# A wavelet convolution on one core: the channel loop written out, seven slots for X, loads moved ahead of stores, and ScalarE's and VectorE's order changed

## The chip, the cores and the metric

The kernel runs on one core of a Trainium2 chip. The metric is the device time of that core in microseconds (us), lower is better.

## The reference

`x` is 8 x 96 x 224 x 224 in float32. It is normalised in 32 groups of three channels, goes through a depthwise 5x5 convolution and a three-level Haar wavelet branch with its own 5x5 convolutions, and the sum is added to `x`.

```python
def conv(x):                       # x = group norm of the input
    cur = x
    for i in range(3):
        co = haar2d(cur)           # 2x2 sums and differences, times 0.5
        cur = co[:, :, 0]
        level_coeffs.append(dwconv(co, wconv_w[i]) * wscale[i])
    next_ll = 0
    for i in reversed(range(3)):
        next_ll = ihaar2d(level_coeffs[i] with its first part + next_ll)
    return dwconv(x, base_w) * base_scale + base_b + next_ll
return x + conv(group_norm(x, 32 groups))
```

## The kernel before

All 8 images of one channel are one tile: 112 partitions (14 row blocks of 16 rows x 8 images) by 16 x 224 values. The work runs channel by channel, 96 **periods**, and all five engines are written out by hand, each with its own order, joined by semaphores. `X` holds six channels in six slots; slot `k % 6` is loaded in four parts (`load_part`, L199), its result is added in place and stored from there in four parts (`store_part`, L204).

What each engine does in the period of channel k:

- **TensorE (PE)**: the convolution at full resolution for channel k in five column blocks (`own`, `outer`, `inner`, all L650, into the PSUM banks `O`), with weights from the tile `TW0`; the Haar step to level 1 (`haar_1`, L663) and to level 2 (`haar_2`, L676); the convolutions of levels 2 and 1 (`level_2`, `own_1`, and `outer_1`, which runs in the next period; also L650, into the banks `A`); and between them the transposes of channel k+1 in seven groups (`transposes`, L643). The transposes of groups 0 and 1 use the banks `S0` and `S1`, which `haar_1` has just filled, and so wait for `h1_low`.
- **ScalarE (ACT)**: `n1_out` of the channel before (L371, waits for `outer_1`), `normalise` of channel k+1 in three pieces (L356), the high halves in float16 of what PE left in `S` (`high_t` L332, `high_1` L338, `high_2` L343), `n2_out` (L363), and in every third period a square root (L377).
- **VectorE (DVE)**: the low halves (`low_t` L521, `low_1` L528, `low_2` L534), the addition of the finished blocks to X (`final`, L544), and the statistics of channel k+4 in eight pieces (`chan_stats`, L480). In a period with k % 3 == 1, called fresh here, the mean and variance of the next group follow (L491 to L516), with two small matmuls (L623); ScalarE's next `normalise` waits for their last step (`gn_ready`).
- **GpSimd (POOL)**: adds level 2 to level 1 (`n1_add`, L296) and level 1 to X (`x_add`, L309) for channel k-1.
- **SyncE (SP)** issues every transfer: the weights of channel k+1 (`load_tw`, L214 and L220), then by turns a part of the store of channel k-1 and a part of the load of channel k+5. Channel k+5 goes into the slot that channel k-1 leaves, so a part of its load waits for the store of the same part (`stored[q]`).

The periods stand in a **turn** of six. The first and the last turn are written out, the 14 between are a hardware loop on each engine (`Fori`), so each engine jumps back 13 times. Ahead of the loop, DVE builds the banded weights of all channels (L431 to L460), spreads them into the tiles `EA` and `EB` (L474), and SP writes those to three tables in DRAM (L244 to L248), from which each period's `load_tw` reads. POOL clears `EB` (it lies in X's slots 3 to 5), TW and the halves' tiles first (L283 to L289).

Of the kernel before, what the change touches and what calls it, by code (L numbers as in the profile page):

```python
# [11 lines left out]
def build(nc, x, base_w, base_b, base_scale, wconv_w, wscale, ident_c, avg_c, haar0_c, haar1_c, out):  # L12
    f32 = mybir.dt.float32
    f16 = mybir.dt.float16
# [4 lines left out]
    GC = 3  # L19
# [8 lines left out]
    SLOTS = 6  # L28
    TURNS = C // SLOTS
# [7 lines left out]
    EDGE = 2 * 48  # L37
    PXE = PX + 2 * EDGE

# [9 lines left out]
    with ctx:  # L49
# [8 lines left out]
        XH = sb("XH", [128, 2, 4 * NG, MCOL], f16)  # L58
        XL = sb("XL", [128, 2, 4 * NG, MCOL], f16)
# [23 lines left out]
        EA = sb("EA", [C, 32 * PX], f16)  # L83
# [14 lines left out]
        EB = X[0:C, 3:6, :].rearrange("p s n -> p (s n)").bitcast(f16)[:, 0:32 * PXE]  # L98
# [11 lines left out]
        spread = [sem(f"spread{lv}") for lv in range(LV)]  # L110
        table_in = [sem(f"table_in{lv}") for lv in range(LV)]
# [34 lines left out]
        def at(per, i, k, const=0):  # L146

            return i * (per * SLOTS) + (per * k + const)

        def wait(eng, s, value):  # L150
            if not isinstance(value, int) or value > 0:
                eng.wait_ge(s, value)

        def first_of(i, k):
            return isinstance(i, int) and i * SLOTS + k <= 0

        def past_end(i, k):
            return isinstance(i, int) and i * SLOTS + k >= C

        def group_of(i, k):  # L160
            return i * 2 + (k // GC)
# [4 lines left out]
        def pair(k, v):  # L166
            return (UNITS * k + v) % 2
# [7 lines left out]
        def _(sp):  # L175
            def held(value):
                return value if isinstance(value, int) else sp.compute_val(value)

            def held_address(elements, size):
                place = held(elements)  # L180
                held(place * size)
                return place

            def wait_held(s, value):
                value = held(value)
                if not isinstance(value, int) or value > 0:
                    sp.wait_ge(s, value)

# [3 lines left out]
            def x_place(i, k):  # L192
                return held_address((i * SLOTS + k) * (H * W), 4)

            def load_part(i, k, q, place):
                s = k % SLOTS

                wait_held(stored[q], (i * SLOTS + k - SLOTS + 1) * 16)
                sp.dma_start(X[0:P, s, q * PART:(q + 1) * PART], plane(x, place, q)).then_inc(x_in[s], 16)  # L199

            def store_part(i, k, q, place):
                s = k % SLOTS
                wait_held(xadd_done, at(PARTS, i, k, q + 1))
                sp.dma_start(plane(out, place, q), X[0:P, s, q * PART:(q + 1) * PART]).then_inc(stored[q], 16)  # L204

            def load_tw(i, k):
                b = k % 2
                place = [held_address((i * SLOTS + k) * (32 * n), 2) for n in (PX, PXE)]


                wait_held(o_done, at(UNITS, i, k, -UNITS))
# [10 lines left out]
                wait_held(l2_done, at(1, i, k, -1))  # L222
                for half in range(2):
                    half_tile(TW2, 2, half, 0)
                wait_held(l1_done, at(1, i, k, -1))
# [14 lines left out]
            for k in range(GC):  # L240
                for q in range(PARTS):
                    load_part(0, k, q, x_place(0, k))
# [8 lines left out]
            sp.wait_ge(pads_clear, 9)  # L251
            load_tw(0, 0)
            for k in range(GC, SLOTS):
                for q in range(PARTS):
                    load_part(0, k, q, x_place(0, k))


            def turn(i):
                for k in range(SLOTS):
                    if not past_end(i, k + 1):  # L260
                        load_tw(i, k + 1)
                    store = not first_of(i, k)
                    load = store and not past_end(i, k + 5)
                    out_place = x_place(i, k - 1) if store else 0
                    in_place = x_place(i, k + 5) if load else 0
                    for q in range(PARTS + 1):
                        if store and q < PARTS:
                            store_part(i, k - 1, q, out_place)
                        if load and q > 0:
                            load_part(i, k + 5, q - 1, in_place)  # L270

            turn(0)
            with sp.Fori(1, TURNS - 1) as i:
                turn(i)
            turn(TURNS - 1)
            for q in range(PARTS):
                store_part(TURNS, -1, q, x_place(TURNS, -1))
# [4 lines left out]
        def _(pool):  # L282
            nc.gpsimd.memset(X[0:C, 3:6, :], 0.0).then_inc(edges_clear, 1)  # L283
            for t in (TW0, TW1, TW2):
                nc.gpsimd.memset(t[:, :, :], 0.0).then_inc(pads_clear, 1)
            for t in (XH, XL):
                nc.gpsimd.memset(t[:, :, :, :], 0.0).then_inc(pads_clear, 1)
            for t in (XH1, XL1, XH2, XL2):
                nc.gpsimd.memset(t[:, :, :], 0.0).then_inc(pads_clear, 1)  # L289

            def n1_add(i, k):
                wait(pool, n1_evac, at(1, i, k, 1))
# [6 lines left out]
            def x_add(i, k):  # L299
                wait(pool, n1_ready, at(1, i, k, 1))  # L300
                wait(pool, fin, at(UNITS, i, k, UNITS))
                for q in range(PARTS):
                    v = X[0:P, k % SLOTS, q * PART:(q + 1) * PART].rearrange(
# [8 lines left out]
            def turn(i):  # L312
                for k in range(SLOTS):
                    if not first_of(i, k):
                        n1_add(i, k - 1)
                        x_add(i, k - 1)

            turn(0)
            with pool.Fori(1, TURNS - 1) as i:
                turn(i)  # L320
            turn(TURNS - 1)
            n1_add(TURNS, -1)
            x_add(TURNS, -1)

        @block.scalar
        def _(act):
            nc.scalar.memzero(ZP[:, :, :, :, :]).then_inc(pads_clear, 1)

            def high_t(i, k, g):
                wait(act, t_full, at(NG, i, k, g + 1))  # L330
                src = s_bank(g)[:, 0:4 * P].rearrange("p (j m) -> p j m", m=P)
                nc.scalar.activation(XH[:, k % 2, 4 * g:4 * g + 4, SHIFT:SHIFT + P], src, ACT.Copy).then_inc(t_high, 1)  # L332

            def high_1(i, k, h):
                n = 4 if h == 0 else NG - 4
                wait(act, h1_full, at(2, i, k, h + 1))
# [3 lines left out]
            def high_2(i, k):  # L340
# [42 lines left out]
            for n in range(3):  # L383
                normalise(0, 0, n)
# [502 lines left out]
```

## Time and profile before

| | us |
|---|---|
| median of 3 runs (lowest, highest) | 2127.27 (2124.82, 2127.78) |
| the profiled execution, its own time | 2123.19 |
| its span, first to last instruction | 2121.4 |
| PE busy in it | 1842.7 (87%) |
| DVE / ACT / POOL busy | 1512.7 / 967.1 / 993.9 |
| mean DMA rate | 173 GB/s |

Times are those of one profiled execution, counted from its first instruction. "Busy" is the time in which an engine had an instruction in work. The ends of matmuls are modelled by the profiler, so the distance between the starts of two matmuls is the safer reading. "issue" as a releaser means that nothing the profile shows was waited for.

### The profile page before, as it was taken

The page shows a single profiled execution, that of the slowest core. Times are in us where ns is not written, and L with a number is a line of the kernel's source. Part 1 is how long each engine was busy: PE and PEld are TensorE (multiplying, and loading weights), DVE is VectorE, ACT ScalarE, POOL GpSimd, SP SyncE. Part 2 cuts the span into 40 slices and gives each one's busy share as a digit, 9 for nine tenths or more (in the row PEclk, how much of TensorE's full clock was granted, in tenths as well). Part 3 has the DMA queues.
Part 4 walks back from the last instruction along what each step waited for, and adds up shares of the span by engine and source line. Part 5 has one row for each costly group of instructions (what it writes and reads, how often), then busy time and mean ns, then how long its engine had stood idle before and what let it go on. Part 6 is the DMA issues. An engine that isn't in the chain of part 4 may idle for free.

```text
span 2121.4 us, 99805 instructions
## 1 busy us (share of the span) xinstructions
PE 1842.7 (87%) x41696; PEld 1675.0 (79%) x41696; DVE 1512.7 (71%) x3294; ACT 967.1 (46%) x1669; POOL 993.9 (47%) x974
## 2 busy tenths in 40 slices
PE   0289998989989899897989989899898989989996
PEld 0178887878878788787878878788787878878886
DVE  9387876767767678676777767678676868767763
ACT  1244454545545445454545545444454545545542
POOL 5034553535444445353535444445353535545445
PEclk9999999999999999999999999999999999999998
DMA  6556666665656566565665656566565666666643
GB/s 178 173 153 192 186 179 175 180 190 159 190 157 187 153 190 180 165 176 161 182 188 156 195 152 186 159 190 179 170 188 161 188 175 173 180 174 178 189 124 100
DMA packets 148219, 366.59 MB, mean 173 GB/s; under 512 B 24608, under 2 KB 61472, under 8 KB 147488
## 3 DMA queue, kind: packets, MB, share of 16 engines
q1 hardware_dynamic: 147776, 360.00, 59.5%
q8 instruction: 361, 5.91, 1.2%
q14 instruction: 82, 0.67, 0.1%
HBM read 194.56 MB, written 165.35 MB: 170 GB/s over the span
## 4 chain that ended last, share of the span: by engine, by line
PE 49%; issue 15%; DVE 13%; DMA 11%; POOL 6%; ACT 3%; SPq 3%; ACTq 0%; DVEq 0%; POOLq 0%
PE O L650 27%; PE A L650 10%; PE S L643 9%; DMA out<-X 7%; POOL X L309 4%; DVE X L544 3%; DVE ST L480 3%; DMA X<-in_x 2%; DMA table<-X 2%; DVE XL L521 2%; POOL N L296 2%; DVE XL L528 1%; ACT XH L338 1%; ACT N L371 1%; SPq L199 1%
## 5 line engine op out<-in xcount | busy, mean ns | idle before, releaser
L650 PE MATMUL O<-TW,XH 64*128 64x96 f16 (+3 forms) x16128 | 1084.5, 218 | 74.7 <-issue 56.9
L650 PEld LDWEIGHTS O<-TW,XH 64*128 64x128 f16 (+1 forms) x16128 | 790.7, 96 | 159.3 <-issue 123.6
L650 PE MATMUL O<-TW,XL 64*128 64x96 f16 (+3 forms) x8064 | 839.8, 218 | 47.5 <-issue 47.5
L309 POOL TENSOR_TENSOR X<-X,N 112x448 f32<-112x448 f32 x768 | 769.6, 1043 | 14.3 <-POOL N L296 13.4
L296 POOL TENSOR_TENSOR N<-N 112x448 f32<-112x448 f32 x192 | 194.9, 1036 | 1108.3 <-ACT N L371 1108.3
L650 PEld LDWEIGHTS O<-TW,XL 64*128 64x128 f16 (+1 forms) x8064 | 527.5, 96 | 51.0 <-issue 50.7
L544 DVE SCALAR_TENSOR_TENSOR X<-O,X 112x448 f32<-112x448 f32 (+2 forms) x960 | 509.2, 572 | 43.3 <-PE O L650 39.2
L332 ACT ACTIVATE XH<-S 128x448 f16<-128x448 f32 x672 | 335.0, 543 | 364.1 <-PE S L643 289.7
L480 DVE BATCH_NORM_STATS2 ST<-X 112x6 f32<-112x448 f32 x768 | 438.1, 614 | 33.4 <-DMA X<-in_x 33.1
L521 DVE TENSOR_TENSOR XL<-S,XH 128x448 f16<-128x448 f32 x672 | 393.8, 618 | 76.1 <-ACT XH L332 67.8
L643 PE MATMUL S<-ident,XN 112*128 112x112 f32 x2688 | 341.3, 265 | 78.9 <-DVE XL L528 58.3
L650 PE MATMUL A<-TW,XH 64*128 64x80 f16 (+5 forms) x8256 | 405.7, 201 | 1.3 <-issue 1.3
L356 ACT ACTIVATE XN<-X,NB,RG 112x1024 f32<-112x1024 f32 (+1 forms) x288 | 398.6, 1385 | 2.0 <-DVE SQ L516 1.3
L528 DVE TENSOR_TENSOR XL<-S,XH 128x448 f16<-128x448 f32 x192 | 99.7, 561 | 394.0 <-ACT XH L338 394.0
L650 PE MATMUL A<-TW,XL 64*128 64x96 f16 (+6 forms) x4128 | 375.7, 201 | 0.0
L643 PEld LDWEIGHTS S<-ident,XN 112*128 112x128 f32 x2688 | 270.7, 142 | 109.1 <-DVE XL L528 59.9
L650 PEld LDWEIGHTS A<-TW,XH 64*128 64x128 f16 (+1 forms) x8256 | 348.8, 98 | 1.0 <-issue 0.9
L650 PEld LDWEIGHTS A<-TW,XL 64*128 64x128 f16 (+1 forms) x4128 | 253.6, 97 | 0.7 <-issue 0.7
L371 ACT ACTIVATE N<-A 112x448 f32<-112x448 f32 x192 | 93.9, 541 | 239.6 <-PE A L650 239.6
L363 ACT ACTIVATE N<-A,bias 112x112 f32<-112x112 f32 x192 | 57.6, 351 | 316.0 <-PE A L650 316.0
L338 ACT ACTIVATE XH<-S 128x448 f16<-128x448 f32 x192 | 84.7, 498 | 18.5 <-PE S L663 18.5
L343 ACT ACTIVATE XH<-S 128x224 f16<-128x224 f32 x96 | 34.3, 358 | 121.5 <-PE S L676 121.5
(56 smaller groups left out, 505.3 us busy)
## 6 DMA issues: line engine op xcount, KB each, us to landing
X<-in_x SPq DMA_DIRECT2D x384, 392.0 KB
out<-X SPq DMA_DIRECT2D x384, 392.0 KB
TW<-table SPq DMA_DIRECT2D x384, 72.0 KB
TW<-table SPq DMA_DIRECT2D x384, 30.0 KB
table<-X SPq DMA_DIRECT2D x2, 4032.0 KB, 20.1
table<-EA SPq DMA_DIRECT2D x1, 2880.0 KB, 15.6
XN<-in_wconv_w SPq DMA_DIRECT2D x1, 112.5 KB, 2.2
ident<-in_ident SPq DMA_DIRECT2D x1, 49.0 KB, 1.8
```

What stands on the lines that cost most here:

```text
L296: op = nc.gpsimd.tensor_tensor(v[:, :, a, :, :], v[:, :, a, :, :], n, ALU.add)
L309: op = nc.gpsimd.tensor_tensor(v[:, :, a, :, :], v[:, :, a, :, :], n, ALU.add)
L332: nc.scalar.activation(XH[:, k % 2, 4 * g:4 * g + 4, SHIFT:SHIFT + P], src, ACT.Copy).then_inc(t_high, 1)
L338: nc.scalar.activation(XH1[:, 4 * h:4 * h + n, SHIFT:SHIFT + P], src, ACT.Copy).then_inc(h1_high, 1)
L356: nc.scalar.activation(dst, src, ACT.Identity, scale=RG[0:P, 0:1], bias=NB[0:P, 0:1]).then_inc(norm_done, 1)
L371: op = nc.scalar.activation(N1[0:P, b * 4 * HC:(b + 1) * 4 * HC], A[b][0:P, 0:4 * HC], ACT.Copy, scale=0.5 / (S_X * S_W))
L480: op = nc.vector.bn_stats(ST[0:P, 8 * (k % GC) + c, :], X[0:P, k % SLOTS, c * PIECE:(c + 1) * PIECE])
L521: return nc.vector.tensor_tensor(XL[:, k % 2, 4 * g:4 * g + 4, SHIFT:SHIFT + P], src, XH[:, k % 2, 4 * g:4 * g + 4, SHIFT:SHIFT + P], ALU. ...
L528: nc.vector.tensor_tensor(XL1[:, 4 * h:4 * h + n, SHIFT:SHIFT + P], src, XH1[:, 4 * h:4 * h + n, SHIFT:SHIFT + P], ALU.subtract).then_inc( ...
L544: op = nc.vector.scalar_tensor_tensor(t, bank_view(O[pair(k, v)][b], 8, e1 - e0)[0:P], 1.0 / (S_X * S_W), t, ALU.mult, ALU.add)
L643: op = nc.tensor.transpose(bank[:, n * P:(n + 1) * P], XN[0:P, at_n:at_n + 128], ident[:, :])
L650: op = nc.tensor.matmul(bank, lhs, rhs, start=not begun[0], stop=True, skip_group_check=True)
```

## The change

- The loop over turns is gone: each engine's 96 periods stand one after the other, and semaphore values and addresses are constants.
- X has seven slots. A load of channel ch+5 waits for the store of channel ch-2, not ch-1. SP issues the four loads at the head of the period, the first two between the weight loads, and the four stores behind them. The room comes from `EA`, which now lies in the tiles of XH and XL.
- ACT: `high_1` stands ahead of `n1_out`, and `normalise(ch+1, 1)` behind `high_t` 0 and 1.
- DVE: the first two of the eight statistics of channel ch+4 stand ahead of `low_1`. Channel 3's and 4's statistics stand at the end of period 0.
- Initial zeros: POOL has none left. ACT clears ZP, only the edges of `EB`, the TW tiles and the small halves, and of XH and XL only the border columns, once table 0 is out.
- Tables: table 1 is spread first, then 0, then 2; each goes out as rows 0 to 15 and then the rest, and the first weight loads wait for the first rows alone. Four channels are loaded ahead, not three.

```diff
-    SLOTS = 6
-    TURNS = C // SLOTS
+    SLOTS = 7
+    FIRST = 16
-        XH = sb("XH", [128, 2, 4 * NG, MCOL], f16)
-        XL = sb("XL", [128, 2, 4 * NG, MCOL], f16)
+        XHL = sb("XHL", [128, 2, 2, 4 * NG, MCOL], f16)
+        XH, XL = XHL[:, 0, :, :, :], XHL[:, 1, :, :, :]
-        EA = sb("EA", [C, 32 * PX], f16)
+        EA = XHL[0:C, :, :, :, :].rearrange("p a b n m -> p (a b n m)")[:, 0:32 * PX]
...
-            sp.wait_ge(spread[0], 1)
-            sp.dma_start(table[0].ap(), EA[:, :]).then_inc(table_in[0], 16)
-            sp.wait_ge(spread[1], 1)
-            sp.dma_start(table[1].ap(), EB).then_inc(table_in[1], 16)
-            sp.wait_ge(spread[2], 1)
-            sp.dma_start(table[2].ap(), EB).then_inc(table_in[2], 16)
+            for lv, tile in ((1, EB), (0, EA), (2, EB)):
+                sp.wait_ge(spread[lv], 1)
+                for c0, c1, s in ((0, FIRST, table_first), (FIRST, C, table_in)):
+                    sp.dma_start(table[lv].ap()[c0:c1, :], tile[c0:c1, :]).then_inc(s[lv], 16)
+            sp.wait_ge(pads_clear, 8)
+            for lv in range(LV):
+                sp.wait_ge(table_first[lv], 16)
+            load_tw(0)
+
             for lv in range(LV):
                 sp.wait_ge(table_in[lv], 16)
...
-            turn(0)
-            with sp.Fori(1, TURNS - 1) as i:
-                turn(i)
-            turn(TURNS - 1)
+            for ch in range(C):
+                parts = iter(range(PARTS) if not past_end(ch + 5) else ())
+
+                def next_load():
+                    for q in parts:
+                        load_part(ch + 5, q, x_place(ch + 5))
+                        break
+
+                if not past_end(ch + 1):
+                    load_tw(ch + 1, next_load)
+                for q in range(PARTS):
+                    next_load()
+                if ch > 0:
+                    for q in range(PARTS):
+                        store_part(ch - 1, q, x_place(ch - 1))
...
-            nc.gpsimd.memset(X[0:C, 3:6, :], 0.0).then_inc(edges_clear, 1)
-            for t in (TW0, TW1, TW2):
-                nc.gpsimd.memset(t[:, :, :], 0.0).then_inc(pads_clear, 1)
-            for t in (XH, XL):
-                nc.gpsimd.memset(t[:, :, :, :], 0.0).then_inc(pads_clear, 1)
-            for t in (XH1, XL1, XH2, XL2):
-                nc.gpsimd.memset(t[:, :, :], 0.0).then_inc(pads_clear, 1)
...
             nc.scalar.memzero(ZP[:, :, :, :, :]).then_inc(pads_clear, 1)
+            edges = EB.rearrange("c (e n) -> c e n", n=PXE)
+            for e0 in (0, EDGE + PX):
+                nc.scalar.memzero(edges[:, :, e0:e0 + EDGE]).then_inc(edges_clear, 1)
+            for t in (TW0, TW1, TW2):
+                nc.scalar.memzero(t[:, :, :]).then_inc(pads_clear, 1)
+            for t in (XH1, XL1, XH2, XL2):
+                nc.scalar.memzero(t[:, :, :]).then_inc(pads_clear, 1)
...
+            act.wait_ge(table_first[0], 16)
+            act.wait_ge(table_in[0], 16)
+            for t in (XH, XL):
+                for m0, m1 in ((0, SHIFT), (SHIFT + P, MCOL)):
+                    nc.scalar.memzero(t[:, :, :, m0:m1].rearrange("p b n m -> p (b n) m")).then_inc(pads_clear, 1)
+            act.wait_ge(pads_clear, 12)
...
-                    if not first_of(i, k):
-                        n1_out(i, k - 1)
-                    if more:
-                        normalise(i, k + 1, 0)
-                    for h in range(2):
-                        high_1(i, k, h)
+                if more:
+                    normalise(ch + 1, 0)
+                for h in range(2):
+                    high_1(ch, h)
+                if ch > 0:
+                    n1_out(ch - 1)
...
-            dve.wait_ge(pads_clear, 10)
+            dve.wait_ge(pads_clear, 1)
...
+            dve.wait_ge(edges_clear, 2)
+            spread_table(1, EB)
             spread_table(0, EA)
-            dve.wait_ge(edges_clear, 1)
-            spread_table(1, EB)
...
-            chan_stats(0, 3, 0, 8)
...
+                stats = ch > 0 and not past_end(ch + 4)
+                if stats:
+                    chan_stats(ch + 4, 0, 2)
+                for h in range(2):
+                    low_1(ch, h)
...
+                if ch == 0:
+
+                    chan_stats(3, 0, 8)
+                    chan_stats(4, 0, 8)
```

How instructions stand on ACT in the period behind a fresh one, before (the name N is N1 and N2, XH also XH1 and XH2):

```order
65 L377 ACTIVATE SQ<-SQ 112x1
66 L371 ACTIVATE N<-A 112x448 x2
67 L356 ACTIVATE XN<-X,NB,RG 112x1024
68 L338 ACTIVATE XH<-S 128x4x112
69 L338 ACTIVATE XH<-S 128x3x112
70 L356 ACTIVATE XN<-X,NB,RG 112x1024
71 L332 ACTIVATE XH<-S 128x4x112 x2
72 L343 ACTIVATE XH<-S 128x2x112
```

and in the changed kernel, in an ordinary period (XHL is XH and XL in one tile):

```order
77 L339 ACTIVATE XN<-X,NB,RG 112x1024
78 L321 ACTIVATE XH<-S 128x4x112
79 L321 ACTIVATE XH<-S 128x3x112
80 L354 ACTIVATE N<-A 112x448 x2
81 L315 ACTIVATE XHL<-S 128x4x112 x2
82 L339 ACTIVATE XN<-X,NB,RG 112x1024
83 L326 ACTIVATE XH<-S 128x2x112
```

The two N instructions moved from ahead of the first normalising piece to behind the Haar halves, and the second normalising piece behind the two transposed groups. On DVE, from `final` of block 0 on, before:

```order
108 L544 SCALAR_TENSOR_TENSOR X<-O,X 112x8x52 x2
109 L521 TENSOR_TENSOR XL<-S,XH 128x4x112 x2
110 L480 BN_STATS ST<-X 112x6 x2
111 L534 TENSOR_TENSOR XL<-S,XH 128x2x112
112 L480 BN_STATS ST<-X 112x6
113 L544 SCALAR_TENSOR_TENSOR X<-O,X 112x8x56 x2
```

and in the changed kernel, from the end of one period into the next:

```order
84 L505 TENSOR_TENSOR XHL<-S,XHL 128x4x112 x3
85 L464 BN_STATS ST<-X 112x6 x2
86 L512 TENSOR_TENSOR XL<-S,XH 128x4x112
87 L512 TENSOR_TENSOR XL<-S,XH 128x3x112
88 L528 SCALAR_TENSOR_TENSOR X<-O,X 112x8x52 x2
89 L505 TENSOR_TENSOR XHL<-S,XHL 128x4x112 x2
90 L518 TENSOR_TENSOR XL<-S,XH 128x2x112
91 L464 BN_STATS ST<-X 112x6
```

The pair of statistics moved from between `low_t` 1 and `low_2` to ahead of `low_1`.

## Rows read from the trace of the kernel before

**Rows 1.** The waits of PE over the whole run: total us, times, longest
```profile
PE O L650 <- issue: 104.4, 39, 5.2
PE S L643 <- DVE XL L528: 58.3, 75, 7.3
```
**Rows 2.** `haar_2` on PE in three periods, six-period turns apart: durations, first and last start
```profile
L676 PE MATMUL S<-XH,haar x4: 269/269/270, 234.6 to 234.6; 128*32 128x224 f16 x4
...
L676 PE MATMUL S<-XH,haar x4: 270/270/270, 1879.3 to 1879.3; 128*32 128x224 f16 x4
...
L676 PE MATMUL S<-XH,haar x4: 270/270/270, 1996.8 to 1996.8; 128*32 128x224 f16 x4
```
**Rows 3.** Timeline of PE at one jump back: start us, busy us, [idle before it]
```profile
595.90 0.24 PE L650 MATMUL A<-TW,XL 128*128 128x80 f16 x2
601.31 0.32 PE L650 MATMUL O<-TW,XH 64*128 64x80 f16 x4 [5.18 <-issue]
...
604.10 0.26 PE L650 MATMUL O<-TW,XL 64*128 64x96 f16 x1 [2.17 <-issue]
```
**Rows 4.** Timeline of PE in an ordinary period, around its wait for DVE
```profile
558.54 0.36 PE L663 MATMUL S<-XL,haar 128*32 128x448 f16 x4
...
560.37 0.33 PE L650 MATMUL O<-TW,XL 128*128 128x192 f16 x2
561.42 0.83 PE L643 MATMUL S<-ident,XN 112*128 112x112 f32 x6 [0.72 <-DVE XL L528]
```
**Rows 5.** Timeline of ACT in the same stretch
```profile
558.17 0.98 ACT L371 ACTIVATE N<-A 112x448 f32<-112x448 f32 x2 [1.90 <-PE A L650]
559.03 1.24 ACT L356 ACTIVATE XN<-X,NB,RG 112x1024 f32<-112x1024 f32 x1
560.17 0.88 ACT L338 ACTIVATE XH<-S 128x448 f16<-128x448 f32 x2
```
**Rows 6.** Timeline of DVE in the same stretch
```profile
560.74 1.04 DVE L528 TENSOR_TENSOR XL<-S,XH 128x448 f16<-128x448 f32 x2 [3.81 <-ACT XH L338]
```
**Rows 7.** Behind a fresh period: DVE's last statistics step, then ACT
```profile
519.96 0.06 DVE L516 MEMSET SQ<- 112x1 f32 x1
...
520.14 1.24 ACT L356 ACTIVATE XN<-X,NB,RG 112x1024 f32<-112x1024 f32 x1
521.28 0.88 ACT L338 ACTIVATE XH<-S 128x448 f16<-128x448 f32 x2
```
**Rows 8.** Timeline of PE in the last turn, which is straight code
```profile
2011.39 0.22 PE L650 MATMUL O<-TW,XH 64*128 64x96 f16 x2 [0.77 <-issue]
```
**Rows 9.** One period by engine: us, busy (instructions), PEclk, DMA share, GB/s
```profile
486.00:505.20 19.20, 18.77 (x441) 17.10 (x433) 14.45 (x29) 9.89 (x17) 10.04 (x11) 1.00 0.65 187
```
**Rows 10.** The 16 scaling instructions of L445 ahead of the loop: ns min/median/max
```profile
L445 DVE TENSOR_SCALAR XN<-XN x16: 192/956/20935, 6.1 to 30.0; 96x75 f32<-96x75 f32 x16
```
**Rows 11.** Timeline of all engines ahead of the loop
```profile
2.04 4.00 ACT L327 ACTIVATE ZP<-ZP 96x4560 uint32<-96x4560 uint32 x1
...
29.49 0.43 POOL L289 MEMSET XL<- 128x288 f16 x1
...
68.31 6.29 DVE L474 COPY X<-ZP 96x480 f16<-96x480 f16 x32 [5.24 <-DMA table<-X]
...
82.14 0.62 DVE L521 TENSOR_TENSOR XL<-S,XH 128x448 f16<-128x448 f32 x1 [0.99 <-ACT XH L332]
...
92.63 1.72 SPq L214 DMA_DIRECT2D TW<-table  x4
...
98.59 0.31 PE L650 MATMUL O<-TW,XH 64*128 64x80 f16 x4 [17.07 <-DMA TW<-table]
...
106.34 4.32 DVE L480 BATCH_NORM_STATS2 ST<-X 112x6 f32<-112x448 f32 x8 [23.58 <-DMA X<-in_x]
```
**Rows 12.** Stretches ahead of the loop, columns as in rows 9
```profile
8.00:29.00 21.00, 0.00 (x0) 0.00 (x0) 21.00 (x9) 1.63 (x3) 21.00 (x8) 1.00 0.91 222
40.00:62.00 22.00, 1.04 (x4) 0.90 (x4) 20.29 (x62) 0.20 (x1) 0.00 (x0) 1.00 0.93 304
```

More of the change, by code:

```diff
@@ L249, in _ @@
+            load_tw(0)
             for lv in range(LV):
                 sp.wait_ge(table_in[lv], 16)
-            sp.wait_ge(pads_clear, 9)
-            load_tw(0, 0)
-            for k in range(GC, SLOTS):
+            for ch in range(SLOTS - 3, 5):
                 for q in range(PARTS):
[L255 to L270, printed above, removed]
@@ L310, in x_add @@
                     op.then_inc(xadd_done, 1)
-            def turn(i):
-                for k in range(SLOTS):
-                    if not first_of(i, k):
[L315 to L323, printed above, removed]
+            for ch in range(C):
+                if ch > 0:
+                    n1_add(ch - 1)
+                    x_add(ch - 1)
+            n1_add(C - 1)
+            x_add(C - 1)
         @block.scalar
@@ L414, in _ @@
-            turn(0)
-            with act.Fori(1, TURNS - 1) as i:
-                turn(i)
-            turn(TURNS - 1)
-            n1_out(TURNS, -1)
+                normalise(0, n)
+            act.wait_ge(table_first[0], 16)
[4 more added lines that the diff above has]
+            act.wait_ge(pads_clear, 12)
@@ new lines, in _ @@
+            for g in range(NG):
+                high_t(0, g)
+            for ch in range(C):
+                more = not past_end(ch + 1)
+                if more:
+                    normalise(ch + 1, 0)
+                for h in range(2):
+                    high_1(ch, h)
+                if ch > 0:
+                    n1_out(ch - 1)
+                if more:
+                    for g in (0, 1):
+                        high_t(ch + 1, g)
+                    normalise(ch + 1, 1)
+                high_2(ch)
+                if more:
+                    normalise(ch + 1, 2)
+                    for g in (2, 3):
+                        high_t(ch + 1, g)
+                n2_out(ch)
+                if more:
+                    for g in (4, 5, 6):
+                        high_t(ch + 1, g)
+                if ch % GC == 1 and not past_end(ch + 2):
+                    root(group_of(ch) + 1)
@@ L420, in _ @@
+            n1_out(C - 1)
         @block.vector
@@ new lines, in period @@
+                outer(ch, 0, begun[0])
+                if ch > 0:
+                    outer_1(ch - 1)
+                inner(ch, 0, begun[0])
+                haar_1(ch)
+                own(ch, 0, begun[0]).then_inc(o_done, 1)
+                if more:
+                    transposes(ch + 1, 0)
+                    transposes(ch + 1, 1)
+                wait(pe, fin, at(UNITS, ch, 0))
+                own(ch, 1, begun[1])
+                haar_2(ch)
+                outer(ch, 1, begun[1])
+                wait(pe, fin, at(UNITS, ch, 1))
@@ L835, in _ @@
             for g in range(NG):
-                transposes(0, 0, g)
-            def turn(i):
-                for k in range(SLOTS):
-                    period(i, k)
-            turn(0)
-            with pe.Fori(1, TURNS - 1) as i:
-                turn(i)
-            turn(TURNS - 1)
-            outer_1(TURNS, -1)
+                transposes(0, g)
+            for ch in range(C):
+                period(ch)
+            outer_1(C - 1)
 def kernel(x, L0_conv_base_w, L0_conv_base_b, L0_conv_base_scale, L0_conv_wconv_w, L0_conv_wscale):
```

432 lines of the change are left out of this document (190 added, 242 removed).

## The prediction, made before the changed kernel was run

> **What bounds the kernel now.** I read the waits of PE first, because PE is the busiest engine. In the whole run it lists two large causes: "issue", 104.4 us in 39 waits, and VectorE's `low_1` (L528) ahead of the transposes, 58.3 us in 75 waits [rows 1]. The rest of the waits there are small, so PE's own work is what bounds the kernel, with these two in it. The window of one period says the same: PE 18.77 us busy of 19.20, DVE 14.45, ACT 9.89, POOL 10.04, DMA share 0.65 [rows 9]. Anything that shortens a period must take one of PE's waits away.
>
> Where does "issue" lie? The timeline of PE shows it at the end of a turn: the last matmul of the loop body starts at 595.90, the next, the first of the body, at 601.31 after 5.18 us of idleness, and a second gap of 2.17 us ends at 604.10 [rows 3]. The starts of `haar_2`, once per period, price the whole jump, with what it costs in clock and refilling. From 234.6 to 1879.3 lie 13 turns of six periods, each with one jump back: 126.5 us a turn. From 1879.3 to 1996.8 lie six periods too, which leave the loop without a jump: 117.5 us [rows 2]. So a jump costs 9.0 us.
>
> Where does the wait for `low_1` come from? `own` of block 0 starts its last two matmuls at 560.37, some 0.08 apart, so the transposes could start at 560.54; they start at 561.42, **0.88 us** late [rows 4]. DVE's `low_1` starts at 560.74, having stood idle for 3.81 us, released by ACT's `high_1` [rows 6]. ACT is the late one: `n1_out` from 558.17, `normalise` from 559.03 and only then `high_1` from 560.17 [rows 5].
>
> **The change, part by part.** The sum is made against the profiled execution's 2123.2 us. The median of the runs is 4.1 higher; that is added at the end.
>
> 1. *The jumps.* All 13 go: 13 x 9.0 = **-117 us**. What is late next is nothing in the code; it is the same straight code that the control turn of rows 2 is made of.
>
> 2. *`high_1` ahead of `n1_out`.* N's two instructions start at 558.17 and the next engine instruction at 559.03 [rows 5]: 0.86 us leave the path to `high_1`. `normalise(ch+1, 0)` needs neither and can run before, while ACT waits. Then `high_1` starts when PE has written S0, about 0.5 us after `haar_1` starts, and `low_1` ends some 1.2 us later (0.57 from `high_1` to `low_1` and as much for `low_1` itself, rows 5, 6). That is before `own` of block 0 ends, so the wait of 0.88 goes; I take 0.85. DVE's two statistics ahead of `low_1` cost 2 x 0.54 = 1.1 us (eight take 4.32, rows 11) inside its 3.81 us of idleness; if their cover went, so would 1.1 us a period. `n1_out` itself is now about 1.5 us later, and so are `n1_add` and the stores; POOL is busy for 10.04 of 19.20 us [rows 9], which hides it. But this holds in two periods of three only. Behind a fresh period, DVE's last step of the statistics ends at 520.02, ACT's `normalise` starts at 520.14 and `high_1` at 521.28 [rows 7]. There `normalise` waits for `gn_ready`, not for `n1_out`, and it still stands ahead of `high_1`, so about 0.1 of the 0.85 goes. 64 x 0.85 = **-54 us**, and nothing for the 32 others.
>
> 3. *Two statistics off DVE's full stretch.* In fresh periods DVE reaches `low_t` 4 and the mean's copy about 0.1 us late; 32 x 0.1 = **-3 us**.
>
> 4. *Gaps in straight code.* The last turn shows an idle time of 0.77 us by "issue" in the middle of straight code [rows 8]. Of the 39 such waits in rows 1, 26 are the two at each jump, so 13 are of this kind; where they fall between `outer_1` and the transposes the wait of part 2 covered them, and now they count. I take one in three periods, less what the loop already shows: **+15 us**, between 0 and +45 (one in each period at 0.77, less the covered 32 periods). The Trainium skill (Runtime: NRT & Kernel Launch, Instruction fetch mechanics) says that instructions are fetched ahead in blocks while code runs straight on, and that crossing a block is mostly hidden. By that this term would be near 0 and the sum 15 us lower; the 0.77 us row speaks against a zero.
>
> 5. *Ahead of the loop.* PE's first convolution starts at 98.59 [rows 11]. DVE's 16 scalings last from 6.1 to 30.2, with a longest of 20.9 us and a shortest of 0.19 [rows 10], and DVE is free as POOL's last clearing ends (29.92, rows 11). Without POOL they take at most 16 x 0.19 = 3 us: DVE is 21 us earlier. The Trainium skill (SBUF — State Buffer, Who interferes with whom) says that the loser of the port which DVE and GpSimd share is blocked until the other's instruction ends; by that alone the block would end with POOL's first large clearing, at 9.8, and DVE would gain about 4 us here. The longest scaling ran on through five more clearings, so I take 21. ACT's new zeros cost 4.00 us per 4560 words [rows 11]; the two edges are 3072 words, 2.7 us, done by 9, ahead of DVE's need at about 12. Then transfers bound. 16 loads are 6.4 MB at the 222 GB/s of rows 12: 29 us, to 37. Tables 1 and 0 are 7.1 MB at 304 GB/s [rows 12]: 23 us, to 60. Table 2 can be spread once table 1 is out (about 51), 6.3 us [rows 11], and its first rows leave behind table 0: 62. The border columns of XH and XL (1792 words, 1.6 us at ZP's rate) take ACT from 60 to 62, and channel 0's halves another 8.2 us (from 74.6 to 82.8 in rows 11): 71. The first weights are asked for at 62 but stand in the queues behind the rest of table 2 (3.4 MB, 11 us): about 75. So PE starts at 75: **-24 us**, between -28 (nothing queues) and -10 (the last rows of each table straggle).
>
> 6. *Periods 0 and 1.* Before, DVE waits 23.58 us for X in slot 3 at 106.34 [rows 11] and PE's period 0 is about 10 us too long. Now the statistics of channels 3 and 4, 2 x 4.32, stand at the end of period 0, against some 3 us of idleness there: 6.6 us late in period 1, and PE's clock has to rise again after the wait, as it does now. **0**, between -7 and +5.
>
> 7. *Seven slots, loads first.* In rows 9 DMA is at 0.65 and the loads now have a whole period. **0**, between 0 and +20. Writing the addresses as constants costs and gives nothing, since SP has time.
>
> Sum: -117 - 54 - 3 + 15 - 24 + 0 + 0 = -183, so 2123.2 - 183 = 1940 for a profiled execution and **1944 us** for the median.
>
> **Rivals.**
> - *The freed wait returns.* PE's next dependence, `haar_2` on `low_t` 0 behind `final` of block 0, takes the place of `low_1`, and part 2 gives nothing: 1944 + 54 = 1998. For it: DVE works without a gap from `low_1` to block 3. Against it: 1.1 us of that stretch are taken out.
> - *The head stays as long* (the table rows are what counts): 1944 + 24 = 1968.
> - *Loads ahead of stores crowd the queues.* Four loads and eight weight loads are issued in a row, just where PE runs through its shortest matmuls; a late X stops DVE ahead of `low_1`, a late weight tile stops PE. At 1 us a period, 1944 + 96 = 2040.
> - *Slower than before: straight code is fetched too late.* The mechanism is the gap of rows 8, everywhere. A period holds some 440 matmuls and as many weight loads [rows 9], and straight code never comes back to instructions that it has had. If every period met one gap like a jump's second, 2.17 us [rows 3], it would be 1944 - 15 + 96 x 2.17 = 2137. It decides from (2127 - 1929)/96 = 2.1 us a period on. Against it: the control turn of rows 2 is straight and takes 117.5 us.
> - *The reordering also clears the wait behind fresh periods*, and no gap appears: 32 x 0.75 + 15 less, 1905.
>
> **How the numbers follow.** The forecast's mechanism has a chance of 0.70, the returning wait 0.08, the long head 0.08, the crowded queues 0.06, the slower one 0.04, the last 0.04. The forecast's own ends are 1944 - 4 - 7 - 15 = 1918 and, with the upper ends of two of parts 4 to 7, about 1985. The range takes in the head's rival and the edge of the last: 1912 to 1988. A difference of 0.2% (4 us) is what a measurement of this kernel can tell. All cases but one are faster by more than that: faster 0.95, within it 0.01, slower 0.04.
>
> **What would show it.** In the trace of the changed kernel: `haar_2` steps of 18.4 us in two periods and about 19.3 behind a fresh one, 113 to 116 us for six; no idle time of 5 us on PE behind 80; PE's wait for `low_1` in about 32 periods instead of 75; the first convolution near 75; DVE's 16 scalings in 3 us. If six periods take over 117, part 2 or the queues are wrong. If the waits by "issue" sum to over 60 us, part 4 is.

## The result and the profile after

| | before | changed |
|---|---|---|
| median of 4 runs (lowest, highest), us | 2126.05 (2123.76, 2127.78) | 2009.51 (2001.68, 2010.25) |
| ratio, 95% interval | 1 | 0.9444 (0.9418, 0.947) |
| profiled execution, us (span) | 2123.19 (2121.4) | 2010.25 (2008.5) |
| mean granted clock of PE in it | 0.967 | 0.986 |

The changed kernel is 5.6% faster. The forecast was 1944 with a range to 1988: its direction was right, its size was not, and the time lies outside the range by 22 us. The prediction's own two signs of being wrong are both there: six periods take over 117 us, and the waits by "issue" sum to over 60.

The waits of PE over the whole run of the changed kernel answer to [rows 1]: total us, times, longest.

```profile
PE O L632 <- issue: 43.6, 35, 3.3
...
PE S L625 <- DVE XL L512: 25.1, 31, 6.7
PE S L625 <- issue: 17.1, 12, 3.0
...
PE A L632 <- issue: 4.7, 9, 1.2
```

L632 is the old L650, L625 the transposes, L512 `low_1`. The wait for `low_1` fell from 58.3 us in 75 times to 25.1 in 31, 6.7 of them once, in period 1. "issue" fell from 104.4 to 65.4 us in its three large groups. But 97 of the old 104 us stood at the 26 gaps of the jumps, which are gone; some 9 us were in gaps elsewhere. In the new trace it is 56 gaps, spread over the whole run (58 and 66.4 us with two small ones ahead of the Haar step).

The starts of `haar_2` (L658 now) fourteen turns of six periods apart answer to [rows 2]:

```profile
L658 PE MATMUL S<-XH,haar x4: 270/270/270, 222.3 to 222.3; 128*32 128x224 f16 x4
...
L658 PE MATMUL S<-XH,haar x4: 270/270/270, 1887.3 to 1887.3; 128*32 128x224 f16 x4
```

(1887.3 - 222.3) / 14 = 118.9 us for six periods, where 113 to 116 were forecast and the best turn, from 820.7 to 934.8, takes 114.0.

One ordinary period of the changed kernel, free of gaps, answers to [rows 4 to 6]. First ACT, then DVE, then PE, from the timelines: start, busy, [idle before it].

```profile
816.81 0.89 ACT L321 ACTIVATE XH<-S 128x448 f16<-128x448 f32 x2 [1.25 <-PE S L645]
817.58 0.98 ACT L354 ACTIVATE N<-A 112x448 f32<-112x448 f32 x2
...
815.01 1.14 DVE L464 BATCH_NORM_STATS2 ST<-X 112x6 f32<-112x448 f32 x2
817.39 1.04 DVE L512 TENSOR_TENSOR XL<-S,XH 128x448 f16<-128x448 f32 x2 [1.24 <-ACT XH L321]
...
816.20 0.85 PE L645 MATMUL S<-XHL,haar 128*32 128x448 f16 x16
816.98 1.58 PE L632 MATMUL O<-TW,XHL 128*128 128x160 f16 x18
818.39 0.93 PE L625 MATMUL S<-ident,XN 112*128 112x112 f32 x8
```

`high_1` follows `haar_1` by 0.61 us instead of 1.83, N comes behind it, and the transposes start 2.19 us after `haar_1`, without a wait, where it was 3.08. The two statistics fit into DVE's idle time. Behind a fresh period it is as forecast too: `normalise` still waits for DVE, `high_1` follows it, and PE waits.

```profile
853.93 1.24 ACT L339 ACTIVATE XN<-X,NB,RG 112x1024 f32<-112x1024 f32 x1 [1.32 <-DVE SQ L500]
855.08 0.86 ACT L321 ACTIVATE XH<-S 128x448 f16<-128x448 f32 x2
...
856.41 0.99 PE L625 MATMUL S<-ident,XN 112*128 112x112 f32 x8 [0.61 <-DVE XL L512]
```

So a period without a gap does what was said. The missing time is in the gaps. The longest of them, in PE's timeline:

```profile
941.25 0.59 PE L632 MATMUL O<-TW,XHL 128*128 128x192 f16 x5 [3.29 <-issue]
```

What SP had issued ahead of it (its timeline, start and length of the issuing):

```profile
928.17 0.91 SPq L184 DMA_DIRECT2D X<-in_x  x1
929.13 1.20 SPq L205 DMA_DIRECT2D TW<-table  x2
930.38 0.84 SPq L184 DMA_DIRECT2D X<-in_x  x1
931.26 1.19 SPq L205 DMA_DIRECT2D TW<-table  x2
932.49 1.72 SPq L184 DMA_DIRECT2D X<-in_x  x2
936.85 6.76 SPq L189 DMA_DIRECT2D out<-X  x4
```

And the transfers by kind, in the stretches 929 to 937.7 (one line), 937.7 to 938.4 (one line) and 938.4 to 939.8 (two lines): packets, MB, share of the 16 engines.

```profile
q1 hardware_dynamic: 778, 1.72, 81.8%
...
q1 hardware_dynamic: 44, 0.15, 86.4%
...
q1 hardware_dynamic: 107, 0.34, 82.9%
q8 instruction: 1, 0.02, 5.5%
```

Between 929 and 937.7 no transfer of a block of instructions began, while X and the weights kept the engines at 82%. The block before had landed at 929.9. The next was under way from 938.5 to 939.75, inside the gap, and PE went on 1.5 us behind its landing. Over the gap-free period from 816.2 to 834.6 there were four such blocks, one in 4.6 us:

```profile
q8 instruction: 4, 0.07, 1.6%
```

One gap could be chance, but the times of all packets in this trace say the same. The queue q8 brings 331 blocks of 16 KB in the whole run, one for each 252 of PE's 83392 matmuls and weight loads. So its blocks are taken to be PE's instructions. Each of the 58 gaps ends behind the landing of such a block, 57 of them by 1.2 to 1.65 us and one by 2.1; a moment picked at random has a landing 1.1 to 1.7 us behind it in about one case of ten. Where the gap is over 1.5 us, the block before it had landed 5.6 to 10.5 us before the gap began. In the other runs with straight code, too, nearly every gap ends 1.1 to 1.7 us behind a block (42 of 43 with the loop alone written out, 67 of 68 with spread loads).

A long gap can cost more than its length. Windows of the same place, columns as in [rows 9]:

```profile
930.20:937.70 7.50, 7.50 (x158) 6.61 (x153) 5.30 (x11) 5.77 (x9) 4.95 (x5) 1.00 0.90 222
937.70:941.30 3.60, 0.31 (x5) 0.08 (x3) 0.96 (x2) 0.00 (x0) 3.60 (x5) 1.00 0.81 218
941.30:945.00 3.70, 3.70 (x30) 3.58 (x31) 3.12 (x6) 0.98 (x2) 1.47 (x2) 0.66 0.74 209
945.00:949.00 4.00, 4.00 (x122) 3.65 (x121) 1.84 (x4) 0.60 (x2) 0.00 (x0) 0.89 0.22 71
```

Behind the 3.3 us of idleness the granted clock falls from 1.00 (2.4 GHz) to means of 0.66 and 0.89, that is, to 1.2 GHz for part of these stretches. Ten of the 16 gaps over 1.5 us are followed by such a fall.

Ahead of the loop, the answers to [rows 10, 11] are DVE's 16 scalings (count, and ns of one: min/median/max)

```profile
L429 DVE TENSOR_SCALAR XN<-XN x16: 192/196/211, 6.1 to 7.8; 96x75 f32<-96x75 f32 x16
```

and, from the timelines of ACT, SP and PE,

```profile
65.70 1.97 ACT L373 ACTIVATE XHL<-XHL 128x224 uint32<-128x224 uint32 x4 [20.89 <-DMA table<-XHL]
...
68.99 7.53 SPq L199 DMA_DIRECT2D TW<-table  x4
...
83.38 0.86 PE L632 MATMUL O<-TW,XHL 64*128 64x80 f16 x18 [8.09 <-DMA TW<-table]
```

that is, ACT's wait for table 0, the issue of the first weights and PE's first convolution. The scalings end at 8, not 30. PE starts at 83.4, where 75 was forecast and 98.6 it was.

### The profile page after: what moved, and what is told of

Same layout as the page of the kernel before. It is cut to its first block, busy times and chain, and to the rows that moved or that the text cites. A ratio compares the mean times of both kernels' runs of the same rounds, so it can differ in the third digit from the quotient of the medians.

```text
span 2008.5 us, 93436 instructions
## 1 busy us (share of the span) xinstructions
PE 1820.8 (91%) x41696; PEld 1668.9 (83%) x41696; DVE 1514.1 (75%) x3294; ACT 983.2 (49%) x1682; POOL 963.4 (48%) x964
## 4 chain that ended last, share of the span: by engine, by line
issue 52%; POOL 48%; POOLq 0%
POOL X L288 38%; POOL N L275 10%; POOLq L153 0%; POOLq L49 0%; POOLq L275 0%; POOLq L858 0%
## 5 line engine op out<-in xcount | busy, mean ns | idle before, releaser
L632 PE MATMUL O<-TW,XHL 128*128 128x192 f16 (+3 forms) x24192 | 1177.1, 217 | 54.1 <-issue 43.6
L632 PEld LDWEIGHTS O<-TW,XHL 64*128 64x128 f16 (+1 forms) x24192 | 1017.3, 96 | 141.5 <-issue 111.0
L315 ACT ACTIVATE XHL<-S 128x448 f16<-128x448 f32 x672 | 335.7, 542 | 457.3 <-PE S L625 384.1
L505 DVE TENSOR_TENSOR XHL<-S,XHL 128x448 f16<-128x448 f32 x672 | 395.4, 619 | 112.2 <-ACT XHL L315 102.1
L625 PE MATMUL S<-ident,XN 112*128 112x112 f32 x2688 | 340.7, 265 | 74.2 <-DVE XHL L505 26.9
L632 PE MATMUL A<-TW,XH 64*128 64x80 f16 (+5 forms) x8256 | 398.7, 198 | 3.7 <-issue 3.6
L632 PE MATMUL A<-TW,XL 64*128 64x96 f16 (+6 forms) x4128 | 367.8, 198 | 1.2 <-issue 1.2
L625 PEld LDWEIGHTS S<-ident,XN 112*128 112x128 f32 x2688 | 276.2, 144 | 92.9 <-issue 79.3
L632 PEld LDWEIGHTS A<-TW,XH 64*128 64x128 f16 (+1 forms) x8256 | 341.1, 96 | 5.7 <-issue 5.4
L632 PEld LDWEIGHTS A<-TW,XL 64*128 64x128 f16 (+1 forms) x4128 | 244.0, 96 | 2.0 <-issue 1.9
L512 DVE TENSOR_TENSOR XL<-S,XH 128x448 f16<-128x448 f32 x192 | 99.8, 561 | 115.1 <-ACT XH L321 115.1
L321 ACT ACTIVATE XH<-S 128x448 f16<-128x448 f32 x192 | 84.5, 490 | 92.4 <-PE S L645 92.4
L518 DVE TENSOR_TENSOR XL<-S,XH 128x224 f16<-128x224 f32 x96 | 37.6, 392 | 82.0 <-ACT XH L326 82.0
L645 PE MATMUL S<-XHL,haar 128*32 128x448 f16 (+1 forms) x1536 | 82.7, 334 | 0.9 <-issue 0.9
L645 PEld LDWEIGHTS S<-XHL,haar 128*32 128x32 f16 x1536 | 32.3, 96 | 25.2 <-issue 2.4
```

The costliest lines, as they stand in the source:

```text
L315: nc.scalar.activation(XH[:, ch % 2, 4 * g:4 * g + 4, SHIFT:SHIFT + P], src, ACT.Copy).then_inc(t_high, 1)
L505: return nc.vector.tensor_tensor(XL[:, ch % 2, 4 * g:4 * g + 4, SHIFT:SHIFT + P], src, XH[:, ch % 2, 4 * g:4 * g + 4, SHIFT:SHIFT + P], AL ...
L512: nc.vector.tensor_tensor(XL1[:, 4 * h:4 * h + n, SHIFT:SHIFT + P], src, XH1[:, 4 * h:4 * h + n, SHIFT:SHIFT + P], ALU.subtract).then_inc( ...
L625: op = nc.tensor.transpose(bank[:, n * P:(n + 1) * P], XN[0:P, at_n:at_n + 128], ident[:, :])
L632: op = nc.tensor.matmul(bank, lhs, rhs, start=not begun[0], stop=True, skip_group_check=True)
L645: op = nc.tensor.matmul(dst, haar0[:, :], src, start=part == 0, stop=part == 1, skip_group_check=True)
```

## The experiments

The theory at this point, **theory 1**: blocks of instructions come late behind transfers that stand in a row; the changed kernel issues its loads in a row and frees its stores to do the same. **Theory 2**: straight code brings the gaps, whatever the transfers do. **Theory 3**: the total traffic does. All ratios below are to the kernel before on the same chip, whose median there was 2133, 2135 and 2121 us in the three sets of runs, with 95% intervals. The changed kernel itself did not run again in these sets, so it is compared by its ratio. "Gaps" are the waits by "issue" on PE as in the view above, summed.

**The loop written out, and nothing else.**

```diff
             turn(0)
-            with pe.Fori(1, TURNS - 1) as i:
+            for i in range(1, TURNS - 1):
                 turn(i)
```

(on all five engines, and ACT's bias column without a register)

> The kernel before with its turns written out and nothing else changed. Theory 1 (blocks of instructions come late behind transfers that are issued in a row, as the changed kernel's loads are): the order of transfers is the old one, so the gaps of PE by issue stay as small as in the old straight turns, and the jumps' 117 us go: 2126 - 117 = 2009 to 2020. Theory 2 (straight code itself brings the gaps, whatever the transfers): some 50 us of gaps come with it, 2050 to 2060.

Measured: 2030.66 against 2133.37 us, ratio 0.9515 (0.9477 to 0.9553). The jumps alone are worth 103 us, not 117. The trace has 26.6 us of gaps in its two large groups, 31 in all:

```profile
PE S L643 <- DVE XL L528: 63.1, 83, 7.4
...
PE O L650 <- issue: 13.9, 22, 2.1
PE A L650 <- issue: 12.7, 16, 1.6
```

On the scale of the other set of runs the time is 2023, just past theory 1's range and far from theory 2's. Straight code with the old transfers has gaps, more than the 9 us that the loop showed beside its jumps, but fewer than the changed kernel and none over 2.1 us; the mean granted clock is 0.993.

**SyncE's old order in the changed kernel.**

```diff
                 if not past_end(ch + 1):
-                    load_tw(ch + 1, next_load)
-                for q in range(PARTS):
-                    next_load()
-                if ch > 0:
-                    for q in range(PARTS):
-                        store_part(ch - 1, q, x_place(ch - 1))
+                    load_tw(ch + 1)
...
+                    for q in range(PARTS + 1):
+                        if q < PARTS:
+                            store_part(ch - 1, q, x_place(ch - 1))
+                        if q > 0:
+                            next_load()
```

> The changed kernel with SyncE's old order: all weight loads, then a store and a load by turns (seven slots stay; the stores count on two semaphores by the channel's parity). Theory 1: the gaps of PE by issue some 6 to 9 us behind the first Haar step go, 75 us of gaps fall to 20 to 35, 1960 to 1975. Theory 2: 2005 to 2015, as the changed kernel.

Measured: 2200.82 us, ratio 1.0327 (1.0284 to 1.0369), **slower than the kernel before**. Neither theory said so. Its trace says why, in DVE's and PE's waits:

```profile
DVE ST L470 <- DMA X<-in_x: 239.6, 58, 6.7
...
PE S L631 <- DVE XL L518: 158.0, 62, 6.7
```

The two statistics at the head of a period stand ahead of `low_1`, and with the old order X is not there yet. The moved statistics and the moved loads are one change: the first is only harmless with the second. The run's time could not tell the theories apart, so the order was tried again below without this conflict.

**Stores of half the size.** Each store's row moves `PART // 2` elements; the other half of the output is left out.

> The changed kernel with each store moving half of its part; the other half of the output is left out. Theory 1 (the loads issued in a row): the gaps 6 to 9 us behind the first Haar step stay, those 13 to 15 behind it, at the end of the stores, go: about 1985. Theory 3 (the total traffic makes blocks late): both go, 1950 or less. Theory 2: no change, 2005.

Measured: 1991.65 us, in a single run. Of the gaps, those that begin 6 to 11 us behind the start of `haar_1` stay (45 us in this trace, 44 in the changed kernel's, summed as idle time), and those 13 to 16 us behind it shrink from 20 to 5. That is theory 1's division, and excludes theory 3 in its plain form: the traffic fell by about a fifth and the largest cluster did not move.

**ScalarE's old order.**

```diff
+                if ch > 0:
+                    n1_out(ch - 1)
                 if more:
                     normalise(ch + 1, 0)
                 for h in range(2):
                     high_1(ch, h)
-                if ch > 0:
-                    n1_out(ch - 1)
```

(and `normalise(ch + 1, 1)` ahead of `high_t` 0 and 1 again)

> The changed kernel with ScalarE's old order (N ahead of the normalising piece and the Haar halves). If the reordering gives what the periods of the changed trace say, each of 64 periods without a wait gets 0.85 us back, less the gaps that the wait then covers: 2010 + 40 to 54 = 2050 to 2064. If it gives nothing: 2010.

Measured: 2058.40 us, ratio 0.9636 (0.9583 to 0.9688), against 0.9444 for the changed kernel: 0.0192 of 2126 is 41 us, give or take some 12 by the two intervals. PE's wait for `low_1` is back:

```profile
PE S L625 <- DVE XL L512: 69.8, 89, 6.7
```

The reordering is worth about 41 us of the 54 forecast.

**The old order of transfers without the conflict**: the edit of the second experiment, and the two statistics back behind `low_t` 1.

```diff
-                if stats:
-                    chan_stats(ch + 4, 0, 2)
                 for h in range(2):
                     low_1(ch, h)
...
+                if stats:
+                    chan_stats(ch + 4, 0, 2)
                 low_2(ch)
```

> The changed kernel with SyncE's old order and, too, the two statistics back at their old place, so that VectorE no longer needs X at the head of a period. If it was the late X at the statistics' new place that made the run with the old order alone slow, its 240 us of VectorE waits for X go and it comes near the changed kernel: 1975 to 2010 by theory 1 (few gaps 6 to 9 us behind the first Haar step), 2010 to 2020 by theory 2.

Measured: 1979.49 us, ratio 0.9289 (0.9261 to 0.9316). **The old statistics alone**, with the changed kernel's transfers, in the same set of runs:

> The changed kernel with the two statistics back between the first transposed groups and the level-2 halves. By the prediction's part 3 they are worth about 3 us: 2010 to 2016. If the moved pair takes a stop out of every period instead (VectorE late at the level-2 halves or at block 1), it is 1 us a period: 2100.

Measured: 2012.13 us, ratio 0.9423 (0.9373 to 0.9473), the same as the changed kernel's 0.9444 within the intervals; the 3 us of the prediction's part 3 can't be seen. These two kernels differ in the order of the transfers (and in how stores are counted) alone, and are 33 us apart by the medians, 29 by the ratios: some 30. Their waits of PE, first the run with the old order:

```profile
PE O L638 <- issue: 30.0, 30, 3.7
...
PE A L638 <- issue: 8.8, 16, 1.2
PE S L631 <- issue: 5.9, 4, 1.8
```

and with the new one:

```profile
PE O L632 <- issue: 49.0, 34, 3.9
...
PE S L625 <- issue: 13.0, 10, 2.7
...
PE A L632 <- issue: 5.2, 9, 1.2
```

The mean granted clock is 0.994 with the old order and 0.985 with the new. 0.009 of 2014 us is 18 us of clock; the gaps are 22 us fewer. Both together are 40 us, and these two profiled executions are 39 apart (1976.34 and 2015.41); other waits differ by a few us either way. The `haar_2` marks put it all into the periods: 14 turns of six periods, of 117.0 us with the old order and of 119.7 with the new, make 38 us. The gaps that theory 1 means, those 6 to 11 us behind `haar_1`, are 45 us with the new order and 2 with the old, which instead has 26 us, not 4, in the first three us behind `haar_1`. Theory 1 holds for this difference, and theory 2 falls as its cause. But 48 us of gaps stay with the old order, all groups counted; what makes those blocks late was not tried.

**Loads spread among the stores**, statistics at their new place (stores counted as in the run before).

```diff
-                for q in range(PARTS):
-                    next_load()
-                if ch > 0:
-                    for q in range(PARTS):
-                        store_part(ch - 1, q, x_place(ch - 1))
...
+                    for q in range(PARTS):
+                        store_part(ch - 1, q, x_place(ch - 1))
+                        next_load()
```

> The changed kernel with two loads still between the weight loads and the other two between the first stores (store, load, store, load, store, store), so fewer transfers stand in a row. Theory 1: the gaps 6 to 9 us behind the first Haar step shrink, 1975 to 1995, unless the last load comes too late for the statistics at the head. Theory 2: 2010.

Measured: 1979.35 us, ratio 0.9292 (0.9253 to 0.9332). A second way of breaking up the row of loads gives the same gain, so it isn't the return to the old order that counts. Its gaps are 53 us, 10 of them 6 to 11 us behind `haar_1`.

**The rest of table 2 behind the first weight loads.**

```diff
                 for c0, c1, s in ((0, FIRST, table_first), (FIRST, C, table_in)):
+                    if lv == 2 and c0 > 0:
+                        continue
...
             load_tw(0)
+            sp.dma_start(table[2].ap()[FIRST:C, :], EB[FIRST:C, :]).then_inc(table_in[2], 16)
```

> The changed kernel with the rest of table 2 issued behind the first weight loads instead of ahead of them. If the weight loads of channel 0 stood behind that rest, as the prediction's part 5 has it, PE's first convolution comes about 8 us earlier, at 75, and the time falls by 5 to 8 us; if they stood behind table 0's rest instead, nothing changes.

Measured: 1997.78 us, ratio 0.9373 (0.9337 to 0.9410), by ratio 15 us ahead of the changed kernel, where 5 to 8 were expected. PE's first convolution starts 9 us earlier, and now waits for channel 0's halves instead of the weights:

```profile
74.39 0.87 PE L635 MATMUL O<-TW,XHL 64*128 64x80 f16 x18 [1.38 <-DVE XHL L508]
...
105.72 0.86 PE L635 MATMUL O<-TW,XHL 64*128 64x80 f16 x18 [10.68 <-DMA TW<-table]
```

The second line is not in the changed kernel's trace: the wait for weights is back, for those of channel 1. The start of the third `haar_2` is still 8.9 us earlier (134.3 to 143.2). The other 6 us of the ratio are not accounted for.

**The two together, in two forms.** The old order, the old statistics and the rest of table 2 later:

> SyncE's old order, the old place of the two statistics and the rest of table 2 behind the first weight loads, all in the changed kernel. If the parts add up, the 30 us of the first two and the 9 to 14 us of the last: 0.929 of the kernel before less 10 us, about 1968.

Measured: 1968.38 us, ratio 0.9281 (0.9265 to 0.9296). The spread loads and the rest of table 2 later:

> The changed kernel with two of its loads between the first stores, and the rest of table 2 behind the first weight loads: if the parts add up, about 1968 as well.

Measured: 1968.17 us, ratio 0.9273 (0.9258 to 0.9289). These are the fastest versions, 35 and 36 us ahead of the changed kernel by ratio. The later table's gain hardly shows on top of the order's (0.9289 to 0.9281 and 0.9292 to 0.9273, within the intervals). That both times hit the expected 1968 is luck: the kernel before ran at 2121 us in this set, and by ratio they are some 3 to 5 us short of what was expected.

**The Haar halves ahead of the normalising piece behind a fresh period.**

```diff
-                if more:
+                if more and ch % GC != 2:
                     normalise(ch + 1, 0)
                 for h in range(2):
                     high_1(ch, h)
+                if more and ch % GC == 2:
+                    normalise(ch + 1, 0)
```

> The run before this one with the Haar halves ahead of the normalising piece too, in the periods behind a fresh one alone. There the wait of PE is 0.74 us in 32 periods. The halves then start about 0.5 us earlier, but the normalising piece, which the same transposes need, ends 0.95 us later than now: PE would wait for it, 0.3 to 0.9 us, so between 14 us faster and 5 us slower.

Measured: 1974.29 us, ratio 0.9305 (0.9285 to 0.9325), not faster than the run before it (spread loads, later table). PE now waits for the piece itself:

```profile
PE S L634 <- ACT XN L346: 12.2, 30, 3.0
```

3.0 of these 12.2 us are one wait ahead of the loop that all these runs have, so it is 9.2 us instead of 15.0 for `low_1`. The gaps by issue are 6 us more in this trace. Why the medians lie 6 us the other way isn't shown: of the two profiled executions this one is the shorter (1973.7 to 1977.1).

**One load less between the weights.**

```diff
-                between()
                 wait(sp, l1_done, at(1, ch, -1))
...
+                    if not past_end(ch + 5):
+                        wait(sp, o_done, at(UNITS, ch, 1))
+                    next_load()
```

> The run with spread loads and the rest of table 2 later, with its second load also moved, from between the weight loads to behind block 0 of PE. Theory 1: still fewer gaps 15 to 18 us behind the first Haar step (where weight loads and two loads stand together), 5 to 10 us faster than with two loads there. Theory 2: no difference.

Measured: 1983.73 us, ratio 0.9358 (0.9340 to 0.9377), 16 us slower by the medians (18 by the ratios) than with two loads there. Its gaps are 57 us against 51. Theory 1 in the simple form "the fewer transfers stand in a row, the fewer gaps" does not hold here: this pacing made them no fewer. What part SP's new wait (which holds the first store back as well) has in it was not tried.

## Why the prediction was wrong

The step that failed is part 4, the gaps in straight code, and with it part 7, which put the new order of transfers at nothing. The other parts came out within 15 us each.

**Part 1, the jumps (-117): about right.** The written-out loop alone gained 103 us. The trace has 22 us more of gaps in straight code than the one before, which is more than the 14 us that are missing, so the price of a jump, 9.0 us from [rows 2], was right or a little low. The rival "slower than before", which had these gaps everywhere, did not come true.

**Part 2, `high_1` (-54): right in its mechanism, 41 measured** (give or take 12). The wait went in two periods of three and stayed behind fresh ones, as worked out. That some of the rest are gaps which the old wait covered was not shown: the run with ScalarE's old order has 6 us less of them.

**Part 4, gaps in straight code (+15, at most +45): this step failed.** Its mechanism is there, but it was sized from the last turn and the loop of the kernel before, that is, under the old order of transfers. Its 24 us of gaps in all (one of 0.77 us in three periods, some 9 of them there already) became 66, and behind ten of the 16 longest the clock fell as well. Even in the six runs with the loads broken up they are 38 to 57 us, so the term was too small for straight code itself, and the order of the transfers came on top. The prediction priced the new order (part 7: 0, up to +20) by X and the weights coming late, where they did not, and never asked what else rides on the same 16 engines: PE's own instructions. The rival "loads ahead of stores crowd the queues" named the right cause, with a chance of 0.06, and the wrong victim; the rival of straight code that is fetched too late named the victim and not the cause. The rule of the Trainium skill (Runtime: NRT & Kernel Launch, Instruction fetch mechanics), that crossing a block is mostly hidden, fits the gap-free periods, like the one with four blocks at a data share of 74%; the 66 us, in gaps that end behind a block each, are what is not hidden here.

**Part 5, the head (-24): -15 measured.** The 21 us on DVE, the zeros and the order of events came as said. What was mis-sized is the time at which the tables are out: table 0 landed at 65.6, not 60, and the first rows of table 2, issued at 60.2 with its rest right behind them, at 68.9, not 62. So the first weights were asked for at 69, not 62. From there it took 14 us, where 13 were forecast. With that rest issued later PE starts at 74.4: most of the 14 us are the queue, as worked out.

**Part 6 (0): about +3, and that is a gap.** From PE's first convolution to the third `haar_2` it is 59.8 us (83.4 to 143.2), and it was 56.9 (98.6 to 155.5). The statistics at the end of period 0 cost 6.7 us in period 1, where 6.6 were forecast, and the old wait at that place was 7.3. What is new is one gap by "issue" of 2.7 us, at 99.4; it belongs to part 4.

**Part 7 (0, up to +20): failed with part 4.** The order of the transfers costs some 30 us, between the two kernels that differ in little else. X and the weights were not late: PE waits for weights once, ahead of the loop, and VectorE never for X.

Put together: 1940, plus 42 for gaps of 66 us instead of 24, plus 8 for the head, gives 1990. In nine stretches behind gaps, 34 us in all, the clock stood at its lower level; by estimate half of that, 17 us, was lost. That makes 2007 of the 2010 measured. That only 3 us are left is partly luck, since the misses of parts 1 and 2 overlap with the gaps.

## What to carry to other kernels

PE, with some 870 short instructions a period, gets them here over the same 16 DMA engines as the data, so a burst of loads can stop it although every tile is there in time. Look for idle times by "issue" behind a row of transfers, and whether each ends behind a block of instructions; if so, try loads between stores rather than in one block (some 30 us here, in two forms, while a third placing was 16 us worse than its neighbour). When such a gap is sized from an old trace, the size belongs to the old order of transfers. And two moves that are each small can need one another: with the statistics at the head of the period, the old order of loads was 3% slower than the kernel before.

## What was not expected of the hardware

- No transfer of a block of instructions began in 8.7 us with the queues at 82%, and PE stood still for 3.3 us although a gap-free period fetches one each 4.6 us. PE goes on 1.2 to 1.65 us after the late block has landed, at 57 of 58 gaps. Why one block is late and the next is not stays open: two neighbouring turns of the same code, from 820.7 and from 934.8, take 114.0 and 120.2 us.
- The granted clock falls behind a gap of 3.3 us in the middle of work at full clock (means 0.66 and 0.89 in the next two stretches), and behind gaps down to 1.9 us, but not behind each: the run with the old order and the old statistics has one of 3.7 us at 696 with no fall behind it. In the profiled executions the mean clock is 0.992 to 0.994 where the loads are broken up and X is there in time, and 0.985 to 0.988 where they stand in a row ahead of the stores, even where the longest gap in the groups shown by the waits is 2.7 us (ScalarE's old order).
- DVE's scaling instruction takes 0.19 us in the changed kernel, alone; in the kernel before the same one, begun at 6.1, took 20.9 us, in which GpSimd ended one clearing and ran five more, one after the other [rows 10].
